# Causal attention by head pairs in two row halves, maxima in a ring of three banks

## The edit

- The 16 heads become 8 pairs. One head of a pair has its stack on partitions 0 to 51 and the other on 64 to 115. The maxima read 49 of these rows, the weights 52 (before: 96 and 99). The stacks are no longer cleared; the rows between are not read.
- The stacks are filled from the parts in SBUF by DMA directly, the first 2 pairs and then the other 6. The columns of the projection are reordered on the host for it.
- The maxima are in a ring of three banks (5, 6, 7), which the turned maxima and the turned outputs share; the first pair's also use banks 0 to 3. 44 maxima run ahead of the first step, and then two per step.
- A step is one key tile of a pair, and there are 16 steps a pair, 128 in all. Each step also has one matmul of the identity with 256 columns of the mask into a bank that the step then overwrites.
- The maxima are split into bfloat16 parts before they are turned, one bfloat16 matmul turns all parts, and GpSimd's DMA queue places them. GpSimd scales the tables after the first of these.
- In the diff, long runs of removed lines are left out; they stand in the kernel above.
- ACT copies the sums out (DVE before). A strip of the sums is a head at an even or an odd key tile; a matmul with a constant matrix adds the strips and turns them.

```diff
 D_C = 8
-NH = 4
-GROUPS = HEADS // NH
 PRODUCTS = ((0, 0), (1, 0), (2, 0), (0, 1), (1, 1), (0, 2))
 KPROD = D_C * len(PRODUCTS)
-PAD_ROW, MAX_ROW, ROWS = KPROD, 96, 99
+PAD_ROW, MAX_ROW, ROWS = KPROD, KPROD + 1, KPROD + 4
+FIRST_PAIRS = 2
+BUSY = 256
+PAIR_RANGES = ((0, FIRST_PAIRS), (FIRST_PAIRS, HEADS // 2))
...
-            pool.memset(r.q_all[0:MAX_ROW, :, :], 0.0).then_inc(sem.rows_cleared, 1)
-            pool.memset(r.k_all[:, :, :], 1.0).then_inc(sem.rows_cleared, 1)
...
+def fill(engine, to, parts, i, part, half, which, semaphore):
+    p0, p1 = PAIR_RANGES[which]
+    at, rows = 64 * half + i * D_C, slice(64 * half + p0 * D_C, 64 * half + p1 * D_C)
+    engine.dma_start(to[at:at + D_C, p0:p1, :], parts[rows, part, :]).then_inc(semaphore, 16)
...
             for part in range(3):
                 sp.wait_ge(sem.k_part_ready[part], BLOCKS)
-                sp.dma_start(r.d_k[part], r.k_parts[:, part, :]).then_inc(sem.k_stored[part], 16)
-            for i, (_, part) in enumerate(PRODUCTS):
-                sp.wait_ge(sem.k_stored[part], 16)
-                stack_keys(sp, r, sem, i, slice(0, NH))
+                for i, (_, of) in enumerate(PRODUCTS):
+                    if of == part:
+                        for half in range(2):
+                            fill_keys(sp, r, sem, i, half, 0)
+            for i in range(len(PRODUCTS)):
+                for half in range(2):
+                    fill_keys(sp, r, sem, i, half, 1)
+        @block.gpsimd
+        def _(pool):
+            pool.wait_ge(sem.q_part_ready, 3)
+            for i in range(len(PRODUCTS)):
+                for half in range(2):
+                    fill_queries(pool, r, sem, i, half, 1)
...
+    ring, acc = banks[5:8], banks[4]
+    PAIRS = HEADS // 2
+    MAXES = [(half, qt, kb) for qt in range(WTILES) for kb in range(BLOCKS) for half in range(2)]
+    NM, NSTEP = len(MAXES), TILES
     NTILE = NSTEP // 2
+    LAST = PAIRS * NSTEP
     WFIRST = TILES - WTILES
...
+    LAST_TURN = LAST - NSTEP - 3
+    LEAD, TURN = 12, 4
+    def maxima_by(g):
+        return min(PAIRS * NM, NM + LEAD + 2 * (g + 1))
+    def slot_bank(slot):
+        turns = [*ring, *banks[0:4]] if slot < NM else ring
+        return turns[slot % len(turns)]
+    def taken_for(slot):
+        return slot - 6 if slot < NM else max(NM, slot - 2)
+    turned_slot, outputs_slot, used = [], [], 0
+    for g in range(-1, LAST + 4):
+        for k in range(maxima_by(g - 1) if g >= 0 else 0, maxima_by(g) if g >= 0 else NM + LEAD):
+            used += 1
+            if (k + 1) % NM == TURN and k + 1 > NM:
+                turned_slot.append(used)
+                used += 1
+        if g == LAST_TURN:
+            turned_slot.append(used)
+            used += 1
+        if g >= NSTEP + 4 and g % NSTEP == 4:
+            outputs_slot.append(used)
+            used += 1
+    def turned_max(bank):
+        return bank[0:24, 0:P]
+    def turned_out(bank):
+        return bank[:, 0:WTILES * 2 * (D_C + 1)]
...
         @block.gpsimd
         def _(pool):
-            pool.wait_ge(sem.base_loaded, 16)
-            scale_tables(pool, r, sem, 0)
+            for m in range(PAIRS):
+                pool.wait_ge(sem.slot_taken, turned_slot[m] + 1)
+                for half in range(2):
+                    at = 64 * half + MAX_ROW
+                    pool.dma_start(r.q_all[at:at + 3, m, :].rearrange("i (q t) -> i q t", t=P), r.max_rows[12 * half:12 * half + 12, m % 2, :]
+                                   ).then_inc(sem.max_placed, 16)
+                if m == 0:
+                    pool.wait_ge(sem.base_loaded, 16)
+                    scale_tables(pool, r, sem, 0)
...
+            def maxima(k):
+                m, (half, qt, kb) = k // NM, MAXES[k % NM]
                 keys = max_keys(qt, kb)
-                deep, bank = max_bank(m, i)
-                wait(pe, sem.part_max_done, m * NM + max(0, i - deep + 1))
+                bank = slot_bank(slot)
+                rows = slice(64 * half, 64 * half + MAX_ROW)
+                wait(pe, sem.slot_taken, taken_for(slot + 1 - half))
                 diag = kb == BLOCKS - 1
-                mm = pe.matmul(bank[:, 0:keys], r.q_all[0:MAX_ROW, h, qt * P:(qt + 1) * P], r.k_all[0:MAX_ROW, h, kb * BT:kb * BT + keys],
+                mm = pe.matmul(bank[:, 0:keys], r.q_all[rows, m, qt * P:(qt + 1) * P], r.k_all[rows, m, kb * BT:kb * BT + keys],
                                start=True, stop=not diag, skip_group_check=True)
                 if diag:
                     mm = pe.matmul(bank[:, keys - P:keys], r.ident_bf[:, :], r.causal_bf[:, 0, :], start=False, stop=True, skip_group_check=True)
-                mm.then_inc(sem.max_scored, 1)
+                mm.then_inc(sem.slot_filled, 1)
             def turn_maxima(m):
...
+                pe.wait_ge(sem.max_split, 4 * m + 4)
+                pe.wait_ge(sem.slot_taken, taken_for(slot))
+                pe.matmul(turned_max(slot_bank(slot)), r.max_parts[:, :], r.ident_bf[:, :], start=True, stop=True, skip_group_check=True
+                          ).then_inc(sem.slot_filled, 1)
+            def keep_busy(bank):
+                pe.matmul(bank[:, 0:BUSY], r.ident_bf[:, :], r.mask_bf[:, 0:BUSY], start=True, stop=True, skip_group_check=True)
+            def weights(g):
+                n, kt = g // NSTEP, g % NSTEP
                 q0 = first_query(kt)
...
+                wait(pe, sem.exp_done, g - 1)
+                if kt == 0:
+                    pe.wait_ge(sem.max_placed, 32 * (n + 1))
+                keep_busy(banks[2 * (g % 2)])
                 diag = kt >= WFIRST
-                mm = pe.matmul(bank[:, q0:BT], r.k_all[:, head, kt * P:(kt + 1) * P], r.q_all[:, head, q0:BT],
-                               start=True, stop=not diag, skip_group_check=True)
+                for half in range(2):
+                    rows = slice(64 * half, 64 * half + ROWS)
+                    mm = pe.matmul(banks[2 * (g % 2) + half][:, q0:BT], r.k_all[rows, n, kt * P:(kt + 1) * P], r.q_all[rows, n, q0:BT],
+                                   start=True, stop=not diag, skip_group_check=True)
                 if diag:
                     q1 = (kt - WFIRST + 1) * P
-                    mm = pe.matmul(bank[:, q0:q1], r.ident_bf[:, :], r.causal_bf[:, 1, P - (q1 - q0):P], start=False, stop=True,
+                    for half in range(2):
+                        mm = pe.matmul(banks[2 * (g % 2) + half][:, q0:q1], r.ident_bf[:, :], r.causal_bf[:, 1, P - (q1 - q0):P], start=False,
+                                       stop=True, skip_group_check=True)
+                mm.then_inc(sem.weights_scored, 1)
+            def values(j):
+                n, kt0 = j // NTILE, 2 * (j % NTILE)
+                pe.wait_ge(sem.exp_done, 2 * j + 2)
+                if kt0 == 0:
+                    wait(pe, sem.acc_copied, n)
+                for strip in range(4):
+                    half, kt = strip // 2, kt0 + strip % 2
+                    q0 = first_query(kt)
+                    v0 = (kt * HEADS + 2 * n + half) * (D_C + 1)
+                    mm = pe.matmul(acc[32 * strip:32 * strip + V_COLS, q0:BT], r.v_flat[:, v0:v0 + V_COLS],
+                                   r.weights[:, kt % 4, half, q0:BT],
+                                   start=kt0 == 0, stop=kt0 == NSTEP - 2, skip_group_check=True)
+                mm.then_inc(sem.valued, 1)
+            def turn_outputs(n):
+                pe.wait_ge(sem.acc_copied, n + 1)
+                pe.wait_ge(sem.slot_taken, taken_for(slot))
+                cols = 2 * (D_C + 1)
+                for j in range(WTILES):
+                    mm = pe.matmul(turned_out(slot_bank(slot))[:, j * cols:(j + 1) * cols], r.acc_sb[:, j * P:(j + 1) * P], r.strip_sum[:, :], start=True, stop=True,
                                    skip_group_check=True)
...
+                mm.then_inc(sem.slot_filled, 1)
             k = 0
             def more_maxima(upto):
-                nonlocal k
+                nonlocal k, slot
                 while k < upto:
-                    maxima(*maximum_at(k))
+                    if k == NM * FIRST_PAIRS:
+                        for s in (sem.keys_stacked[1], sem.queries_stacked[1]):
+                            pe.wait_ge(s, FILLS)
+                    maxima(k)
                     k += 1
...
+                    slot += 1
+                    if k % NM == TURN and k > NM:
+                        turn_maxima(k // NM - 1)
+                        slot += 1
+            for s in (sem.keys_stacked[0], sem.queries_stacked[0]):
+                pe.wait_ge(s, FILLS)
+            more_maxima(NM + LEAD)
+            for g in range(LAST + 4):
+                if g < LAST:
+                    weights(g)
+                more_maxima(maxima_by(g))
+                if g == LAST_TURN:
+                    turn_maxima(PAIRS - 1)
+                    slot += 1
+                if g >= 3 and g % 2 == 1:
```

(106 more changed lines are left out.)

230 lines of the change are left out of this document (62 added, 168 removed).

## The program it belongs to

```python
B, T, C = (1, 2048, 128)   # the tokens of this case
H = 16
D = C // H                 # 8
...
qkv = x @ W_qkv + b_qkv
q, k, v = jnp.split(qkv, 3, axis=-1)
...
scores = jnp.einsum('bhqd,bhkd->bhqk', q, k) * scaling
mask = jnp.tril(jnp.ones((t, t), dtype=bool))
scores = jnp.where(mask[None, None, :, :], scores, -jnp.inf)
probs = jax.nn.softmax(scores, axis=-1)
out = jnp.einsum('bhqk,bhkd->bhqd', probs, v)
out = out.transpose(0, 2, 1, 3).reshape(b, t, c)
return out @ W_o + b_o
```

## Where the time went without the edit

| what | value |
|---|---|
| kernel, median of 3 runs | 1016.19 us (1015.62 to 1022.1) |
| the profiled execution's own time | 1022.16 us |
| its span on the slowest core (core 0), with a mean granted clock of 0.849 | 1020.4 us |
| busy: PE, DVE, ACT, GpSimd | 823.3, 662.4, 533.4, 230.0 us |
| first matmul of the causal maxima (line 755) starts | 250.7 us |
| last matmul of the first group's maxima ends, about | 286.5 us |
| first matmul of the weights (line 777) starts | 306.7 us |
| last matmul of the maxima starts | 448.3 us |
| last matmul of the weights starts | 484.6 us |
| GpSimd's clearing of the stacked queries starts | 109.8 us |

### Its profile

The page is one execution under the profiler, slowest core; times in us unless marked ns, Lnnn a source line. Parts: engine busy times, 40 slices in busy tenths (PEclk is TensorE's granted clock), DMA queues, the critical chain, the costliest instruction groups (busy, mean ns, idle before and its releaser), DMA issues. The chain is left out here.

```text
span 1020.4 us, 17907 instructions; the slowest of 8 cores (998.4 to 1020.4 us)
## 1 busy us (share of the span) xinstructions
PE 823.3 (81%) x6211; PEld 443.8 (43%) x6211; DVE 662.4 (65%) x1619; ACT 533.4 (52%) x1506; POOL 230.0 (23%) x237
## 2 busy tenths in 40 slices
PE   2575629853939999999689898989889989998987
PEld 1265203232202223222345554565555566566566
DVE  4996898963957787850476467737656764663673
ACT  2311125641005555568377558846656864774773
POOL 0100770002000000000056206502541640550430
PEclk9788558966558999999798999989799887887997
DMA  4100013005530000000061024204203310410210
GB/s 113 31 1 1 0 31 118 0 21 114 60 39 1 1 1 1 1 1 2 19 177 41 21 75 123 49 1 140 74 21 101 91 31 18 151 44 1 60 38 6
DMA packets 31710, 46.34 MB, mean 45 GB/s; under 512 B 6603, under 2 KB 27124, under 8 KB 30724
## 3 DMA queue, kind: packets, MB, share of 16 engines
q1 hardware_dynamic: 29588, 44.13, 17.9%
q10 hardware_dynamic: 1968, 1.05, 0.5%
q0 software_dynamic: 64, 0.01, 0.0%
HBM read 24.38 MB, written 2.10 MB: 26 GB/s over the span
## 5 line engine op out<-in xcount | busy, mean ns | idle before, releaser
L858 DVE TENSOR_REDUCE part_max<-psum 128x1 f32<-128x512 f32 (+3 forms) x256 | 147.3, 632 | 49.3 <-PE psum L755 42.2
L851 ACT ACTIVATE weights<-psum 128x936 f32<-128x936 f32 (+3 forms) x128 | 110.8, 884 | 130.7 <-PE psum L777 116.9
L1225 ACT ACTIVATE probs<-psum,neg_max,q_scale 128x86 f32<-128x86 f32 (+5 forms) x320 | 130.0, 424 | 45.2 <-DVE neg_max L1307 45.2
L755 PE MATMUL psum<-k_all,q_all 96*128 96x512 bf16 (+3 forms) x256 | 103.8, 428 | 38.6 <-DMA q_all<-query_parts 15.6
L1278 DVE TENSOR_TENSOR products<-psum,tabs 128x464 f32<-128x464 f32 (+5 forms) x192 | 89.5, 526 | 52.1 <-ACT sq_k L1195 30.2
L1363 POOL TENSOR_TENSOR probs<-probs,inv_sums 128x344 f32<-128x344 f32 (+5 forms) x96 | 63.3, 660 | 115.3 <-DVE inv_sums L1316 82.1
L1066 PE MATMUL psum<-ys,w_qk 128*128 128x464 f32 (+5 forms) x192 | 80.4, 547 | 8.7 <-PEq L1394 6.4
L777 PE MATMUL psum<-q_all,k_all 99*128 99x468 bf16 (+3 forms) x256 | 82.9, 355 | 1.2 <-ACT weights L851 0.9
L755 PEld LDWEIGHTS psum<-k_all,q_all 96*128 96x128 bf16 x256 | 25.6, 101 | 133.3 <-DVE part_max L858 98.6
L1078 PE MATMUL psum<-w_v,ys 128*86 128x512 f32 (+5 forms) x160 | 81.9, 638 | 0.0
L1367 POOL MEMSET products<- 128x64 f32 x6 | 0.9, 152 | 358.3 <-POOLq L1866 250.7
(11 more groups left out here) (240 smaller groups left out, 1539.8 us busy)
## 6 DMA issues: line engine op xcount, KB each, us to landing
w_qk<-in_w_qk SPq DMA_DIRECT2D x6, 1024.0 KB
swapped<-products SPq DMA_DIRECT2D x32, 116.0 KB, 2.7
swapped<-products SPq DMA_DIRECT2D x32, 108.0 KB, 2.3
swapped<-products SPq DMA_DIRECT2D x32, 98.0 KB, 2.2
w_v<-in_w_v SPq DMA_DIRECT2D x6, 512.0 KB
wo<-in_w_out SPq DMA_DIRECT2D x6, 512.0 KB
swapped<-products SPq DMA_DIRECT2D x32, 90.5 KB, 2.2
swapped<-products SPq DMA_DIRECT2D x32, 81.5 KB, 2.1
```

Of the source, the lines that this page charges most:

```text
L755: mm = pe.matmul(bank[:, 0:keys], r.q_all[0:MAX_ROW, h, qt * P:(qt + 1) * P], r.k_all[0:MAX_ROW, h, kb * BT:kb * BT + keys], start=True, s ...
L851: act.activation(r.weights[:, i % 4, :, q0:BT], r.pairs[i % 2][:, :, q0:BT], ACT.Exp).then_inc(sem.exp_done, 1)
L858: dve.tensor_reduce(r.part_max[:, a, qt, kb:kb + 1], max_bank(m, i)[1][:, 0:max_keys(qt, kb)], AX.X, ALU.max).then_inc(sem.part_max_done, 1)
L1225: e = act.activation(r.probs[:, n % 3, part, g * kc:(g + 1) * kc], s_ps[part][:, g * kc:(g + 1) * kc], ACT.Exp, bias=r.neg_max[:, n % 2, i ...
```

## On the chip

New time over old: 0.9641, so faster.

The changed kernel takes 981.1 us (median of 4 runs, 977.64 to 986.12) against 1017.26 us before (4 runs, 1015.62 to 1022.1); the ratio is 0.9641 with a 95% interval of 0.9582 to 0.970, or 36 us less. The prediction was 973 us with a range of 950 to 998.

A forecast was written before the change was run, and what follows sets the result against it. VectorE was to set the step: exponentials from 277 us, 138 us for 106 steps, 21 for 22 and 6 for a wait end near 442 instead of 485 us, giving 973 us, with 950 to 998 holding it 8 times in 10.

The forecast's parts named there:

- The clearing lies off the path, I take 0: GpSimd's clearing of the stacks: dropping it was taken to gain 0 us, as it lies off the path.
- The shorter lead: Start of attention: exponentials begin after 44 maxima instead of 64 and a wait, at 277 us, some 30 us earlier.
- about 2 us for the split and its transfer: Between the 44 maxima and the first exponential: about 2 us, added to 251 + 44 x 0.55 to give 277 us.
- The step of 1.30 us: Steps with maxima: two reductions at 0.575 us and about 0.15 us of splitting and outputs; 106 steps take 138 us.
- PE fall below VectorE: Attention's steps: overlapping row halves put PE's time below VectorE's although each step gains a mask matmul.
- 22 at 0.95: Steps behind the last maximum: 22 steps at 0.95 us add 21 us.
- 6 us for a wait: In the steps: a wait for the second set of stacked rows may cost 6 us.
- 160 small matmuls of 86 columns: Matmuls on 64 rows, taken as evidence of deep overlap: 160 of 261 ns fill only 4.7 us.
- The danger named: Clock stays at 1.2 GHz as PE waits for DVE: steps some 2.2 us, kernel 1086 us; slower by over 1%: 0.07.
- the 43 us forecast: Whole attention stage: the last step ends near 442 instead of 485 us, 43 us less.

## Afterwards

### Why the prediction held in the sum, and where its steps missed

**The main cause.** The kernel is faster because GpSimd no longer clears the stacks. The two memsets had held VectorE for 32 us in the experts stage, where PE waits for VectorE. With the clearing alone put back the changed kernel took 1012.9 us, 0.9969 of the time before (0.9931 to 1.0008), against 981.1 us without it. The first causal maximum moved back from 219.2 to 250.2 us. All the rest of the change, the whole rebuilding of attention, is worth 0.3%, with an interval that includes no change.

**"The clearing lies off the path, I take 0" was wrong by 31 us.** No instruction of the program waited for the clearing but the DMAs of the rows. But one VectorE instruction of 8 columns took 32.34 us in the trace of the kernel before and ended with the memset, and a group mean of 2,294 ns for `select` beside a common 0.29 us would have led there. The stage had no matmul from 130 to 140 us.

**The shorter lead was forecast nearly right.** 30 us were expected from 44 maxima ahead of the first exponential instead of 64 and a wait; the lead fell from 56.7 to 31.2 us, by 25. The term that was too small is the "about 2 us for the split and its transfer": on the slowest core the transfer alone took 8.6 us from issue to landing, and PE stood idle for 5.3 us before the first step.

**The step of 1.30 us was the term that failed.** The prediction had PE fall below VectorE, 106 steps at 1.30 us and 22 at 0.95, with 6 us for a wait, 165 us in all. It leaned on 160 small matmuls of 86 columns in another stage, whose durations overlapped almost wholly. Measured were 196.5 us, 20 more than before: 106 steps at 1.63 us and 22 at 1.10, and no wait for the second set of stacked rows. PE did not fall below VectorE. It stayed busy for 18.3 of 20 us, against 15.4 for VectorE. With VectorE's reductions made shorter (414 instead of 681 ns) a step with maxima still took 1.50 us and PE was busy for 19.5 of 20. So PE set most of the step, and the exchange of banks with VectorE the last 0.12 us.

**Why PE did not get faster.** The two row halves do overlap: 256 weight matmuls fill 47.0 us instead of 82.9, and two pairs in a row take 0.42 us where four single matmuls took 0.85. But PE lost about 0.1 us each time it went from a matmul on half the rows to a bfloat16 one on all of them, or back. A causal matmul of 128 columns was followed after 0.06 us by one on 99 rows, and after 0.16 by one on 49. The new mask matmul sits between two pairs and so cost 0.31 us there: without it, the next pair began 0.22 us after the last one, with it 0.53. Summed over a step, weights and maxima gave back 0.31 us and the rest took 0.36, so a step with maxima went from 1.57 to 1.63 us. Behind the last maximum a step went from 0.93 to 1.10, as the mask matmul is there too.

**Part of what the shorter lead gave, the steps took.** Before, 180 of the maxima ran after the first exponential and 76 ahead of it; now it is 212 and 44. With 20 of them moved back ahead of the first exponential the lead grew by 9.8 us and the steps shrank by 4.7. By that rate the 32 moved maxima cost 7.5 us in the steps, an estimate. By the measured steps it is 11: 17 more steps have maxima, at 1.57 - 0.93 us each. The rest of the 20 us is the dearer step, 106 times 0.06 and 22 times 0.17. A part of it is the granted clock, which was 0.50 to 0.69 in the first 20 us of the steps; that part was not separated.

**The danger named was that the granted clock stays at 1.2 GHz. It did not come about.** The windows of the slowest core show 1.00 from 270 us on. Without the mask matmul it came about in part. Behind windows with PE busy for 16.6 to 16.9 of 20 us the clock fell to 0.50 for 40 us on the worst core, and the kernel took 987.95 us. The steps took 188.1 us on the two best cores, 192.9 on the median one and 208.6 on the worst, against a median of 196.5 with the mask matmul. So the mask matmul made most cores a little slower and kept the worst ones from being much slower. As the slowest core gives the time, it probably paid, but the intervals of the two times overlap.

So the 43 us forecast and the 36 measured are near each other by luck. 31 us were gained where 0 was expected. The steps took 32 us more than the 165 forecast, and the lead gave 5 less than its 30.

**Open.** Whether the hold of VectorE ends at a semaphore wait in GpSimd's queue is argued and not isolated. How much of a step an order of matmuls with fewer changes between half and full rows would save was not tried. What made the first transfer of the turned maxima take 8.6 us, where the median of all was 1.6, was not tried either; the DMA engines were about half busy then, filling the stacks.

### What to carry to other kernels

- Look for single instructions far longer than their twins before judging what an "idle" engine's work costs; a group's mean hides them as one in 16. The long GpSimd memsets beside a stage that waits for VectorE were not free here, and cutting them into pieces issued back to back didn't help (1020.57 against 1019.03 us). Do without the memory that needs clearing, or clear it where VectorE doesn't matter.
- Price overlapped matmuls by the distance from start to start, and not by the share of busy time or the durations of another stage. Look at what follows each: in this kernel a change between half and full rows cost as much as half of a 512-column matmul. Count the filler matmul that keeps the clock up as part of the step.
- A shorter lead gains only what the moved work doesn't cost again in the steady part, and only down to the first transfer that the steady part waits for.

### What the runs showed of the hardware that was not expected

- A VectorE `TENSOR_SCALAR` of 128x8 that starts during a GpSimd memset lasted until GpSimd's unbroken row of memsets ended: 32.34 us over two memsets, 33.86 us over 40 pieces of about 0.9 us, and 15.39 and 14.38 us where a semaphore wait divided four memsets in two pairs. The Trainium skill, "SBUF — State Buffer", section "SBUF: two separate sides", has the engine that starts first hold the pair for the whole instruction; in the run with 40 pieces the other engine was blocked across many instructions, and here the measurement decides.
- Not every VectorE instruction was held: in the kernel before, a TENSOR_SCALAR and a cast of one column (0.15 us each, at 109.92 and 110.10 us) and a reciprocal (0.16 us, at 111.48) ran beside the first memset at their usual length. The first one of 8 columns, at 111.75, was held.
- Two pairs of bfloat16 matmuls on two row halves (52 rows and 468 columns, then 49 rows and 512 columns) took 0.42 us, against 0.85 us for four single ones on 96 and 99 rows.
- A change between matmuls on half and on all of the rows cost about 0.1 us each way: 0.31 us from a pair of 512 columns to a matmul on 128 rows, where the next pair follows after 0.22, and 0.16 instead of 0.06 us from a 128-column matmul on 128 rows to one on 49. Behind the value matmuls, which fill 32 columns of the array each, no such cost showed: 0.49 us to either kind.
